# Attention of a graph layer: ScalarE makes the one-hot matrix of one edge tile in four, in two operations

## The chip, the core and the metric

The kernel runs on one core of a Trainium2 chip. The core has five engines, each with its own instruction queue: TensorE (PE in the profile; PEld are its weight loads), VectorE (DVE), ScalarE (ACT), GpSimd (POOL) and SyncE (SP). They meet only at semaphores. SyncE's and GpSimd's queues issue DMA transfers here. The metric is the device time of one execution in microseconds (us); the time of the kernel before is the median of three runs, 3039.3 us.

## The reference, cut to what matters

The program has two graph layers and two feed-forward layers over 3125 nodes of 256 values and 50000 edges. The change is in the first graph layer, an attention over edges with four heads of 64:

```python
scores = jnp.einsum('ehd,ehd->eh', Q[dst], K[src] + 0.2 * rel[:, None, :]) / D ** 0.5
seg_max = jax.ops.segment_max(scores, dst, num_segments=N)
ex = jnp.exp(scores - seg_max[dst])
denom = jax.ops.segment_sum(ex, dst, num_segments=N)
w = ex / denom[dst]
agg = jax.ops.segment_sum(w[:, :, None] * V[src], dst, num_segments=N)
```

A later layer sums messages over the same edges by the same destinations.

## The kernel before

An earlier stage sorts the edges by destination into tiles of 128 edges; all edges of a tile go to one group of P = 125 nodes. A step is U = 4 tiles, and `build_attention` runs STEPS = 104 of them. Eight steps (CS = 8) are a chunk, over which the largest score of each node is found by scans.

The sum over the edges of a tile is a matrix product: `hot`, 128 edges by 125 nodes, is one where the edge goes to the node, and `msg` holds the weighted values. `hot` is made by comparing a row of numbers 0 to 124 (`m.iota`) with the place of each edge's destination in its group (`m.rec[..., R_LO]`, -1 for an edge that is only padding). Two buffers of `hot` alternate by step. Each is also stored to HBM (`hot_d`), from where the later layer loads it.

What each engine does in its pass `now` (engines are apart by up to a pass; LAG = 10):

- VectorE (from L1270): `make(now + 2)` (L1149) turns a row of node and relation numbers, `rowb`, loaded by SyncE and spread over all partitions, into the transposed one-hot matrices `ht`; `modify(now)` (L1161) adds the relations to the keys of three tiles; `one_hot(now - LAG)` (L1182) makes `hot` for all four tiles; `multiply` (L1170) and `total` (L1175) make the scores; four `add`s (L1194) bring the products of earlier steps into `agg`. In two passes of each chunk it has scans and small operations besides.
- ScalarE (from L1039): `weighted(now - LAG)` scales the values of four tiles, a head at a time (16 activations at L1028), and ends with L1030, which counts `s_wv`. Ahead of the last tile stands `lift(now + 1)` (L1036), which takes the keys of one tile from PSUM after TensorE's relations.
- TensorE (from L1122): `queries(now + 1)` (L1062), the first half of `aggregate(now - LAG - 1)` (L1091), `relations(now + 1)` (L1074 to L1080), the second half of `aggregate`. `aggregate(v)` waits for `s_hot` and for `s_wv` of v.
- GpSimd: gathers keys and values of the edges' sources by indirect DMA (L995), four per step; it waits for `modify` of three steps earlier.
- SyncE (L1002 to L1011): for s, first the load of `rowb` for step s, then the store of `hot` for v = s - KEEP, where KEEP = LAG + 3 = 13. Its queue runs in order:

```python
sp.dma_start(rowb[s % R][:, :], m.rows_d[s:s + 1, :].to_broadcast([128, 2 * W])).then_inc(s_row[s % R], 16)
v = s - KEEP
if v >= 0:
    sp.wait_ge(s_hot, v + 1)
    sp.dma_start(m.hot_d[v], hot[v % 2]).then_inc(s_kept[v % 2], 16)
```

So the store of v, made in VectorE's pass v + 10, stands ahead of the load of the row v + 14, which `make` takes in pass v + 12. `one_hot(v)` waits until the aggregation of v - 2 has read the buffer (`s_mm`) and its store has landed (`s_kept`).

Of the kernel before, what the change touches and what calls it, by code (L numbers as in the profile page):

```python
# [12 lines left out]
ALU = mybir.AluOpType  # L13
ACT = mybir.ActivationFunctionType
# [11 lines left out]
P = 125  # L26
# [5 lines left out]
EP = 128  # L32
U = 4
# [5 lines left out]
R_SRC, R_LO, R_TYPE, R_VEC, R_DST = 0, 1, 2, 3, 6  # L39
# [860 lines left out]
def build_attention(nc, m, room):  # L900
# [4 lines left out]
    with ExitStack() as ctx:  # L905
        sem = Sems(nc, ctx)
# [5 lines left out]
        def part(n):  # L912
            used[0] += n
            return room[:, used[0] - n:used[0]]
# [8 lines left out]
        hot = [part(U * P).rearrange("p (u n) -> p u n", u=U) for _ in range(2)]  # L923
# [30 lines left out]
        s_prod = sem("a_prod")  # L954
        s_sum = sem("a_sum")
        s_hot = sem("a_hot")
        s_wv = sem("a_wv")
        s_mm = sem("a_mm")
        s_add = sem("a_add")
# [5 lines left out]
        s_kept = [sem(f"a_kept{b}") for b in range(2)]  # L965
# [9 lines left out]
        def lanes(s):  # L975
            return slice(s % LANE_STEPS * U, s % LANE_STEPS * U + U), s // LANE_STEPS % PLACES
# [4 lines left out]
        @block.gpsimd  # L981
        def _(pool):
            for s in range(STEPS):
                if s >= LANE_STEPS:
                    pool.wait_ge(s_kmod, s - LANE_STEPS + 1)
                    pool.wait_ge(s_rel, s - LANE_STEPS + 1)
                    pool.sem_inc(s_go, 1)
                behind = s - LANE_STEPS * (PLACES - 1)
                if behind >= 0:
                    pool.wait_ge(s_wv, behind + 1)  # L990
                    pool.sem_inc(s_go, 1)
                lane, place = lanes(s)
                for u in range(U):
                    t = s * U + u
                    pool.indirect_dma_start(  # L995
                        out=strip[:, lane.start + u, place:place + 2, :].rearrange("p a d -> p (a d)"), out_offset=None,
                        in_=m.kv_d[:, :], in_offset=bass.IndirectOffsetOnAxis(ap=m.src[:, t:t + 1], axis=0)
                        ).then_inc(s_kv[s % R], 16)

        @block.sync  # L1000
        def _(sp):
            for s in range(STEPS + KEEP):  # L1002
                if s < STEPS:
                    if s >= R:
                        sp.wait_ge(s_ht, s - R + 1)
                    sp.dma_start(rowb[s % R][:, :], m.rows_d[s:s + 1, :].to_broadcast([128, 2 * W])
                                 ).then_inc(s_row[s % R], 16)
                v = s - KEEP
                if v >= 0:
                    sp.wait_ge(s_hot, v + 1)  # L1010
                    sp.dma_start(m.hot_d[v], hot[v % 2]).then_inc(s_kept[v % 2], 16)  # L1011
            for b in range(2):
                sp.wait_ge(s_kept[b], 16 * len(range(b, STEPS, 2)))

        @block.scalar
        def _(act):
            def weighted(s):
                c, k, b = s // CS, s % CS, s % 2
                lane, place = lanes(s)
                w = sc[c % 3]  # L1020
                if s >= 2:
                    act.wait_ge(s_mm, U * (s - 1))
                act.wait_ge(s_w, c + 1)
                for u in range(U):
                    if u == U - 1 and s + LAG + 1 < STEPS:
                        lift(s + LAG + 1)
                    for h in range(H):
                        act.activation(msg[b][:, u, h, 0:HD], strip[:, lane.start + u, place, h * HD:(h + 1) * HD],  # L1028
                                       ACT.Copy, scale=w[:, k * U + u, h:h + 1])
                act.activation(msg[b][:, :, :, HD], w[:, k * U:k * U + U, :], ACT.Copy).then_inc(s_wv, 1)  # L1030

            def lift(s):
                act.wait_ge(s_rel, s + 1)
                if s >= 2:
                    act.wait_ge(s_sum, s - 1)
                act.activation(kmod[s % 2][:, lifted[s % 2], :].rearrange("p (h d) -> p h d", h=H), ps_k, ACT.Copy).then_inc(s_lift, 1)  # L1036

            lift(0)
            for now in range(STEPS + LAG):  # L1039
                c = now // CS - 1  # L1040
                if now % CS == 1 and 0 <= c < NC:
                    act.wait_ge(s_link, LINKS * c + 4)
                    act.activation(fac[:, :], ps_f[:, :], ACT.Exp).then_inc(s_fac, 1)
                if now >= LAG:
                    weighted(now - LAG)
                elif now + 1 < STEPS:
                    lift(now + 1)
                if now % CS == 1 and 0 <= c < NC:
                    act.wait_ge(s_ch, CHAIN * c + LESS)
                    act.activation(sc[c % 3][:, :, :], sc[c % 3][:, :, :], ACT.Exp).then_inc(s_w, 1)  # L1050
# [93 lines left out]
        def _(dve):  # L1144
# [33 lines left out]
            def one_hot(s):  # L1178
                if s >= 2:
                    dve.wait_ge(s_mm, U * (s - 1))  # L1180
                    dve.wait_ge(s_kept[s % 2], 16 * (s // 2))
                dve.tensor_tensor(hot[s % 2][:, :, :], m.iota[:, None, 0:P].to_broadcast([EP, U, P]),  # L1182
                                  m.rec[:, s * U:s * U + U, R_LO:R_LO + 1].to_broadcast([EP, U, P]), ALU.is_equal
                                  ).then_inc(s_hot, 1)

            def add(s, u, tiles):
# [83 lines left out]
            for now in range(STEPS + LAG + 2):  # L1270
                c, k, v = now // CS - 1, now % CS, now - LAG - 1
# [11 lines left out]
                if 0 <= now - LAG < STEPS:  # L1283
                    one_hot(now - LAG)
# [1567 lines left out]
def build_l0(nc, m, a, x_room, rows, vec, half):  # L2852

    with ExitStack() as l1:
        def sb(name, shape, dt=F32):
            return l1.enter_context(nc.sbuf_tensor(name, shape, dt))

        m.hsel = sb("hsel", [128, H])
        m.tsel = sb("tsel", [128, CT])
        m.hsel_t = sb("hsel_t", [H, 128])  # L2860
        m.link = x_room[0:H, NT * D - 2 * T:NT * D].bitcast(BF16).rearrange("h (c t) -> h c t", c=4)
        m.cross = sb("cross", [H, 2, NC])
        m.cut = sb("cut", [128, NC * 128 + 1], BF16)
        m.rel_b = sb("rel_b", [NREL, 3, HD], BF16)
        m.q = sb("q", [P, NT, 3, D], BF16)
        build_sort(nc, m, a, x_room, rows, vec, half)
        build_reload(nc, m, a)
        build_links(nc, m)
        build_attention(nc, m, x_room)
# [89 lines left out]
```

## Time and profile before

| what | value |
|---|---|
| median of three runs | 3039.3 us (3036.06 to 3039.64) |
| the profiled execution | 3041.3 us, its span 3039.5 us |
| busy over the span | TensorE 79%, VectorE 73%, ScalarE 48%, GpSimd 48% |
| the one-hots in the attention (L1182) | 747.2 to 1364.4 us of the span, 104 of them |

The span is the time from the first instruction to the last one. A busy share over the whole span is an average of stages with different limits, so the rows below are of the attention alone. "Plain" is a step without the chunk's work. In a row of the timeline stand the start in us, the duration in us, the engine and the line; SPq is SyncE's queue, where the duration is that of the issue and not of the transfer. q0 is the DMA queue of GpSimd's gathers, q1 that of SyncE's transfers.

### The profile page before, as it was taken

What the parts mean: (1) busy time and instruction counts of PE and PEld (TensorE: products, weight loads), DVE (VectorE), ACT (ScalarE), POOL (GpSimd) and SP (SyncE); (2) the same over time, 40 slices, a digit from 0 to 9 for tenths busy, and PEclk for the clock granted to TensorE, in tenths of its full rate; (3) what the DMA queues carried; (4) which work ended last, traced back from release to release, by engine and by line L of the source; (5) the groups of instructions that cost most, each with busy time, mean ns of one, the idle gap of its engine ahead of it and who ended that gap; (6) DMA issues with size and microseconds to landing.
All of it is one profiled execution on the core that took longest, in us unless ns stands there. A gap on an engine that the chain in (4) does not pass through costs nothing. (4 is left out here: it accounts for less than half of the span.)

```text
span 3039.5 us, 47963 instructions
## 1 busy us (share of the span) xinstructions
PE 2393.4 (79%) x13547; PEld 1762.7 (58%) x13547; DVE 2212.1 (73%) x5444; ACT 1443.9 (48%) x5253; POOL 1448.4 (48%) x1404
## 2 busy tenths in 40 slices
PE   6335455426888888872699799999999699999997
PEld 3223233224555555542477667777777587899996
DVE  8977777728999999976879499999999730222221
ACT  1001000002776767683322399999999412233332
POOL 0577777707666666610000276666665016234342
PEclk9966666658999999986799899999999789999998
DMA  5223333378888878845000577777777441322223
GB/s 123 70 64 98 97 87 92 88 36 260 266 251 260 253 250 258 250 109 128 1 1 1 150 225 217 219 216 221 215 220 194 116 157 18 94 38 37 38 36 68
DMA packets 288299, 419.68 MB, mean 138 GB/s; under 512 B 118888, under 2 KB 200652, under 8 KB 287721
## 3 DMA queue, kind: packets, MB, share of 16 engines
q0 software_dynamic: 91456, 234.61, 27.6%
q1 hardware_dynamic: 167218, 180.43, 21.4%
q10 hardware_dynamic: 29366, 1.56, 0.9%
q8 instruction: 117, 1.92, 0.3%
q14 instruction: 142, 1.16, 0.1%
HBM read 358.58 MB, written 61.03 MB: 138 GB/s over the span
## 5 line engine op out<-in xcount | busy, mean ns | idle before, releaser
L1370 POOL DMA_INDIRECT g_rows<-h_d,src x416 | 419.1, 1008 | 615.2 <-POOLq L74 419.2
L995 POOL DMA_INDIRECT a_strip<-kv_d,src x416 | 403.6, 970 | 287.5 <-issue 140.0
L330 POOL DMA_INDIRECT rec_d<-o_rec_in,o_place x392 | 392.7, 1002 | 214.4 <-issue 112.9
L1028 ACT ACTIVATE x<-a_strip,x 128x64 f32<-128x64 f32 x1664 | 417.4, 335 | 19.5 <-PE a_psv L1091 16.5
L1091 PE MATMUL a_psv<-x 128*125 128x260 f32 x832 | 268.1, 429 | 60.1 <-DVE agg L1194 49.5
L1469 PE MATMUL g_psa<-g_msg,g_hot 128*125 128x256 f32 x832 | 233.1, 404 | 4.8 <-ACT g_hot L1420 3.5
L2541 DVE TENSOR_TENSOR e_w1s<-e_psy,e_room 128x256 f32<-128x256 f32 x56 | 23.8, 425 | 289.6 <-PE e_psy L2744 289.6
L1091 PEld LDWEIGHTS a_psv<-x 128*125 128x125 f32 x832 | 146.4, 199 | 132.4 <-DVE agg L1194 97.9
L2635 POOL DMA_INDIRECT x_d<-e_w1s,e_listed x56 | 111.8, 1997 | 224.1 <-DVE e_w1s L2543 216.1
L2732 PE MATMUL e_psh<-e_w1s,e_h_t 128*128 128x128 f32 x1792 | 209.3, 275 | 0.0
L1469 PEld LDWEIGHTS g_psa<-g_msg,g_hot 128*125 128x125 f32 x832 | 141.0, 189 | 115.3 <-DVE agg L1515 82.2
L2744 PE MATMUL e_psy<-e_w,e_w2s 128*128 x896 | 204.3, 382 | 4.4 <-DMA e_w<-in_L_ffn_W2p 4.4
L2732 PEld LDWEIGHTS e_psh<-e_w1s,e_h_t 128*128 128x128 f32 x1792 | 204.6, 192 | 0.2
L1062 PE MATMUL a_psq<-q,a_ht 125*128 x1248 | 181.7, 290 | 16.2 <-DVE a_ht L1149 15.6
L1194 DVE TENSOR_TENSOR agg<-agg,a_psv 125x260 f32 x416 | 172.1, 414 | 21.8 <-PE a_psv L1091 18.5
L2814 ACT ACTIVATE e_w2s<-e_psh,e_b 128x128 f32<-128x128 f32 x448 | 128.2, 368 | 122.0 <-PE e_psh L2732 122.0
L2744 PEld LDWEIGHTS e_psy<-e_w,e_w2s 128*128 128x128 f32 x896 | 167.2, 192 | 25.4 <-issue 4.6
L1515 DVE TENSOR_TENSOR agg<-agg,g_psa 125x256 f32 x416 | 168.0, 404 | 6.9 <-PE g_psa L1469 5.5
L377 ACT ACTIVATE q<-o_qf 125x256 bf16<-125x256 f32 x75 | 31.0, 414 | 290.3 <-DVE o_qf L642 170.7
L1062 PEld LDWEIGHTS a_psq<-q,a_ht 125*128 125x128 bf16 x1248 | 124.0, 100 | 73.5 <-issue 35.1
L416 PE MATMUL o_ps_base<-o_terms,o_lo_hot_t 125*128 125x26 bf16 x782 | 37.5, 182 | 159.9 <-DVE o_terms L554 159.9
L1415 ACT ACTIVATE g_msg<-g_vec,g_en 128x192 f32<-128x192 f32 x416 | 155.5, 459 | 0.0
(445 smaller groups left out, 5589.1 us busy)
## 6 DMA issues: line engine op xcount, KB each, us to landing
a_row<-rows_d SPq DMA_DIRECT2D x104, 256.0 KB
hot_d<-x SPq DMA_DIRECT2D x104, 250.0 KB, 3.9
g_hot<-hot_d SPq DMA_DIRECT2D x104, 250.0 KB, 4.2
o_row<-dst_rows_d SPq DMA_DIRECT2D x98, 256.0 KB, 3.9
o_row_lo<-lo_rows_d SPq DMA_DIRECT2D x98, 128.0 KB, 4.6
e_w<-in_L_ffn_W1p SPq DMA_DIRECT2D x8, 1024.0 KB
e_w<-in_L_ffn_W2p SPq DMA_DIRECT2D x8, 1024.0 KB
a_strip<-kv_d,src POOLq DMA_INDIRECT x416
```

The source lines that it names most:

```text
L330: pool.indirect_dma_start(out=m.rec_d[:, :], out_offset=bass.IndirectOffsetOnAxis(ap=place[s % RP][:, u:u + 1], axis=0), in_=rec_in[:, U * ...
L995: pool.indirect_dma_start(out=strip[:, lane.start + u, place:place + 2, :].rearrange("p a d -> p (a d)"), out_offset=None, in_=m.kv_d[:, : ...
L1028: act.activation(msg[b][:, u, h, 0:HD], strip[:, lane.start + u, place, h * HD:(h + 1) * HD], ACT.Copy, scale=w[:, k * U + u, h:h + 1])
L1062: last = pe.matmul(ps_q[b][:, u, :], ht[b][0:P, u * EP:(u + 1) * EP], m.q[:, j, k, :], start=k == 0, stop=k == 2)
L1091: pe.matmul(ps_v[u % 2][:, 0:H * HW], hot[b][:, u, :], msg[b][:, u, :, :].rearrange("p h d -> p (h d)"), start=True, stop=True).then_inc(s ...
L1194: dve.tensor_tensor(agg, agg, ps_v[u % 2][:, 0:H * HW], ALU.add).then_inc(s_add, 1)
L1370: pool.indirect_dma_start(out=rows[r][:, u, 64:576], out_offset=None, in_=m.h_d[:, :], in_offset=bass.IndirectOffsetOnAxis(ap=m.src[:, s * ...
L1415: act.activation(msg[s % RM][:, u, 64:256], vec[b][:, u, :], ACT.Copy, scale=en[s % 3][:, u:u + 1])
L1469: last = pe.matmul(ps_a[k][:, u % 2, :], hot[s % RH][:, u, :], msg[s % RM][:, u, :], start=True, stop=True)
L1515: dve.tensor_tensor(m.agg[:, j, :], m.agg[:, j, :], ps_a[u // 2][:, u % 2, :], ALU.add).then_inc(s_sum, 1)
L2732: last = pe.matmul(ps_h[b][:, c * EP:(c + 1) * EP], own[b][:, k, c * 128:(c + 1) * 128], xt[b][:, k, :], start=k == 0, stop=k == 1)
L2744: last = pe.matmul(ps_y[b][:, 0:D], ht[b][:, c, :], w2[:, e, c, :], start=c == 0, stop=c == NF - 1)
```

## The change

VectorE compares three tiles instead of four. The `hot` of the fourth tile is made by ScalarE inside `weighted`: after the first tile's activations, the absolute value of place minus number (Abs), and after the second tile's, Relu of one minus that, which is one where they are equal and zero elsewhere, as both are whole numbers. The Abs waits until the store of the buffer's last use has landed; the Relu waits for the Abs by a new semaphore, `s_far`. TensorE needs no new wait, since `s_wv` comes after both. SyncE's store of `hot` waits for `s_wv` besides `s_hot`.

```diff
@@ build_attention, sync
                     sp.wait_ge(s_hot, v + 1)
+                    sp.wait_ge(s_wv, v + 1)
                     sp.dma_start(m.hot_d[v], hot[v % 2]).then_inc(s_kept[v % 2], 16)
@@ weighted, scalar
                 for u in range(U):
+                    if u == 1:
+                        act.wait_ge(s_kept[b], 16 * (s // 2))
+                        act.activation(hot[b][:, U - 1, :], m.iota[:, 0:P], ACT.Abs, scale=-1.0,
+                                       bias=m.rec[:, s * U + U - 1, R_LO:R_LO + 1]).then_inc(s_far, 1)
+                    if u == 2:
+                        act.wait_ge(s_far, s + 1)
+                        act.activation(hot[b][:, U - 1, :], hot[b][:, U - 1, :], ACT.Relu, scale=-1.0,
+                                       bias=m.ones[:, 0:1])
                     if u == U - 1 and s + LAG + 1 < STEPS:
                         lift(s + LAG + 1)
@@ one_hot, vector
-                dve.tensor_tensor(hot[s % 2][:, :, :], m.iota[:, None, 0:P].to_broadcast([EP, U, P]),
-                                  m.rec[:, s * U:s * U + U, R_LO:R_LO + 1].to_broadcast([EP, U, P]), ALU.is_equal
+                few = U - 1
+                dve.tensor_tensor(hot[s % 2][:, 0:few, :], m.iota[:, None, 0:P].to_broadcast([EP, few, P]),
+                                  m.rec[:, s * U:s * U + few, R_LO:R_LO + 1].to_broadcast([EP, few, P]), ALU.is_equal
                                   ).then_inc(s_hot, 1)
```

## Rows read from the trace of the kernel before

**Rows 1.** The page's first line.

```profile
span 3039.5 us, 47963 instructions
```

**Rows 2.** Busy time by stretch: two plain steps, then six steps of the tail.

```profile
core 0: us, PE busy (x) PEld busy (x) DVE busy (x) ACT busy (x) POOL busy (x), PEclk, DMA share, GB/s
1003.79:1009.24 5.45, 4.88 (x34) 3.25 (x34) 5.45 (x11) 4.13 (x18) 2.50 (x3) 1.00 0.89 263
1009.24:1014.69 5.45, 5.00 (x34) 3.25 (x34) 5.45 (x11) 4.32 (x19) 4.02 (x5) 1.00 0.76 228
...
1341.44:1364.99 23.55, 15.95 (x48) 8.16 (x48) 14.00 (x31) 23.55 (x103) 0.00 (x0) 0.93 0.18 66
```

**Rows 3.** Groups by line, 740 to 1380 us: busy us, mean ns, idle before.

```profile
L995 POOL DMA_INDIRECT a_strip<-kv_d,src x372 | 361.0, 970 | 207.2 <-issue 128.4 <-DVE x L1161 78.7
...
L1194 DVE TENSOR_TENSOR agg<-agg,a_psv 125x260 f32 x416 | 172.1, 414 | 21.8 <-PE a_psv L1091 18.5 <-DVE agg L1194 2.1 <-issue 0.5
...
L1170 DVE TENSOR_TENSOR x<-x,a_psq 128x1024 f32<-128x1024 f32 x95 | 114.8, 1208 | 0.1
...
L1182 DVE TENSOR_TENSOR x<-iota,rec 128x500 f32<-128x500 f32 x104 | 69.5, 668 | 0.0
```

**Rows 4.** Timeline of a plain step, and the start of the second after it.

```profile
1003.79 0.47 DVE L1149 TENSOR_SCALAR a_ht<-a_row,part 128x1024 bf16<-128x1024 bf16 x1
...
1004.66 2.97 ACT L1028 ACTIVATE x<-a_strip,x 128x64 f32<-128x64 f32 x12 [0.55 <-PE a_psv L1091]
...
1005.72 0.66 DVE L1182 TENSOR_TENSOR x<-iota,rec 128x500 f32<-128x500 f32 x1
...
1006.41 0.32 SPq L1011 DMA_DIRECT2D hot_d<-x  x1
1006.77 0.43 SPq L1006 DMA_DIRECT2D a_row<-rows_d  x1
...
1007.66 0.70 PE L1080 MATMUL a_psr<-a_strip,ident 128*128 128x256 f32 x2
...
1008.40 0.38 ACT L1036 ACTIVATE x<-a_psr 128x256 f32<-128x256 f32 x1 [0.77 <-PE a_psr L1080]
...
1009.64 0.22 ACT L1030 ACTIVATE x<-x 128x16 f32<-128x16 f32 x1
...
1014.69 0.47 DVE L1149 TENSOR_SCALAR a_ht<-a_row,part 128x1024 bf16<-128x1024 bf16 x1
```

**Rows 5.** SyncE's queue over a chunk's long steps: the stores of the one-hot.

```profile
1022.76 0.32 SPq L1011 DMA_DIRECT2D hot_d<-x  x1
...
1030.44 0.32 SPq L1011 DMA_DIRECT2D hot_d<-x  x1
...
1038.66 0.32 SPq L1011 DMA_DIRECT2D hot_d<-x  x1
```

**Rows 6.** DMA queues, packets, MB: 1011.4-1012.2, 1012.2-1013.2, 1017.4-1018.0, 1042.1-1043.1 us.

```profile
q1 hardware_dynamic: 4, 0.01, 2.0%
...
q0 software_dynamic: 49, 0.15, 90.8%
...
q1 hardware_dynamic: 2, 0.00, 1.0%
...
q1 hardware_dynamic: 33, 0.05, 19.1%
```

**Rows 7.** The store of the one-hot (L1011), issue to landing, all 104.

```profile
DMA to landing us min/median/max: 2.2/3.9/9.3
```

**Rows 8.** Timeline of the later graph layer: four activations of 128x125.

```profile
1853.73 1.27 ACT L1420 ACTIVATE g_hot<-g_hot,g_rz 128x125 f32<-128x125 f32 x4
```

**Rows 9.** Timeline of the tail: ScalarE's activations of two steps.

```profile
1353.21 3.91 ACT L1028 ACTIVATE x<-a_strip,x 128x64 f32<-128x64 f32 x16
...
1357.13 3.91 ACT L1028 ACTIVATE x<-a_strip,x 128x64 f32<-128x64 f32 x16
```

**Rows 10.** ScalarE's groups: the later graph layer's only table load.

```profile
L1400 ACT ACT_TABLE_LOAD x1 | 1.3, 1283 | 0.0
```

More of the change, by code:

```diff
@@ L956, in build_attention @@
         s_hot = sem("a_hot")
+        s_far = sem("a_far")
         s_wv = sem("a_wv")
```

## The prediction

> **What bounds the kernel now.** The change touches one stage, the attention, so I read that stage and not the shares of the whole span. First, busy time by stretch: in two plain steps of 5.45 us VectorE is busy all 5.45, while ScalarE has 4.13 and 4.32, TensorE 4.88 and 5.00, at a granted clock of 1.00, the higher of its two levels [rows 2]. So VectorE sets the plain step, and TensorE's clock has no part in it. Second, the groups by line: the one-hot (L1182) takes 0.67 us of every step [rows 3]. Third, the timeline of one step, for what follows what: VectorE starts a step with `make` at 1003.79; ScalarE starts `weighted` at 1004.66, gets through three of four tiles in 2.97 us and then idles until TensorE's relations end at 1007.66 + 0.70 = 1008.36; `lift`, the fourth tile and the short L1030 bring it to 1009.86. SyncE issues the store of the one-hot at 1006.41, 0.02 us after VectorE has made it, and the next row load 0.36 us behind it [rows 4]. Fourth, the last ten steps, which have no queries left: there ScalarE is busy 23.55 of 23.55 us and VectorE 14.00 [rows 2], and `weighted` starts every 3.92 us [rows 9]. VectorE binds the body, ScalarE the tail.
>
> **Part 1, VectorE makes 375 columns, not 500.** From 260 to 1024 columns its elementwise operations go from 414 to 1208 ns [rows 3]: 1.04 ns a column. 125 columns fewer are 0.13 us. VectorE has no idle in a plain step, so this is on the path: the step goes from 5.45 to 5.32. One-hots run from step 10 on, and the last 12 of 104 are in the stretch that VectorE doesn't bind: 92 x 0.13 = 12.0 us gained, if nothing else ends the step. Below 5.32 there is little left: GpSimd's gathers need (361.0 + 207.2 - 78.7) / 372 = 1.32 us each, where 78.7 of the idle was waiting for VectorE, so 5.26 for four [rows 3].
>
> **Part 2, ScalarE gets Abs and Relu.** The nearest row is an activation of the same 128x125 float32 shape with one operand per partition: four in 1.27 us, so 0.32 each and 0.64 for the two [rows 8]. Bounds: 0.25 each, as the 64-column ones here (2.97 / 12), and 0.4, the time of one taken alone with little overlap. In the body they stand ahead of `lift`, where ScalarE idles: the three tiles would end at 1007.63 + 0.64 = 1008.27, still before 1008.36 [rows 4]. So the body pays nothing; its cover is 0.09 us, and what exceeds that delays L1030 by as much. ScalarE's own work per step becomes 3.92 + 0.38 for `lift` + 0.64 = 4.94 us, under 5.32 [rows 4, 9]. In the tail there is no cover: nine back-to-back steps x 0.64 = 5.7 us lost (4.5 to 7.2).
>
> The Trainium skill (ScalarE: Activation LUTs, Rules for kernel authors) says to give relu and additions to VectorE, which is faster per element. The trace agrees on the price, 0.13 against 0.64 us, and in the body the idle ScalarE hides it; by the rule alone the whole 104 steps would lose, by the rows only the tail does.
>
> **Part 3, waits that should cost nothing.** Abs waits for the store of two steps earlier. That store would be issued 6.1 us after its step's start and the buffer is wanted two steps plus 1.9 us after that start, 12.5: 6.4 us for a landing of 3.9 in the median and 9.3 at most [rows 7]. Queued behind Abs are two tiles and `lift`, for which TensorE's next relations and VectorE's `modify` wait; a landing near the maximum would cost some 3 us once. Relu waits for Abs, but four activations lie between them.
>
> **Part 4, the wait on SyncE, which is the costly one.** The store of one-hot v now also waits for `s_wv`, the end of the whole `weighted(v)`. Queued behind it on SyncE is the row load for four steps ahead, which VectorE's `make` takes two steps later. In the step above the store moves from 1006.41 to 1009.89 and the row load from 1006.77 to 1010.25 [rows 4]. The `make` that needs the row started at 1014.69 [rows 4], and with two shorter steps would start at 1014.43. That leaves 4.18 us from issue to landing.
>
> What does a row load take? The page has no landing time for it, so I bound it by the packets of SyncE's queue q1 [rows 6]. Of the load issued at 1006.77 packets are still moving in 1011.4 to 1012.2, and after that only the gathers' queue moves: 4.6 to 5.4 us. Of the load issued at 1012.23 the last two packets come after 1017.4: 5.2 or more. Where VectorE's long step lets the gathers rest, the load issued at 1039.02 ends within 1042.1 to 1043.1: 3.1 to 4.1. I take 5.3, from the plain steps, because DMA there is 0.76 to 0.89 busy [rows 2] and a step that gets a little longer doesn't change that much. So the row comes x = 5.3 - 4.18 = 1.1 us late; the bounds are 0 (4.1) and 2.0 (6.2, a queue busier than in these two steps).
>
> How often is x paid? The end of L1030 releases the row load, that releases `make` two steps later, and that step and the next lead to the relations, `lift` and L1030 three steps on: the loop spans three steps, so x is paid once in three, unless a long step gives it room. Of eight steps two or three are long, by 2.2 to 2.8 us, for the chain work of a chunk: the store's issues lie 7.68 and 8.22 us apart there [rows 5], not 5.45. That leaves six steps of eight in the tight loop, so two payments a chunk. Row loads 14 to 103 stand behind such a store: 90 loads, 11.25 chunks, 22.5 payments, 22.5 x 1.1 = 25.2 us (0 to 45).
>
> The Trainium skill (DMA: Bandwidth & Descriptors, Anatomy of one DMA) gives 2.0 us plus bytes over 436 GB/s, measured on GpSimd's queue. For the store and the load behind it (506 KB) that is an estimate of 3.2 us, and the row would be in time. The trace differs: the store alone takes 3.9 us in the median [rows 7], and both together 4.4 even where the gathers rest.
>
> **Sum.** -12.0 + 5.7 + 25.2 = +18.9 us. The profiled execution took 3041.3 us (span 3039.5 [rows 1] and 1.8 around it), 2.0 above the median of the three runs, 3039.3. So 3060.2 on its scale and 3058.2 on that of the median.
>
> **The rivals.** *In time:* the row load takes under 4.2 us at its new place, because the gathers happen to rest there. Then only parts 1 and 2 count: 3039.3 - 12.0 + 5.7 = 3033.0. It decides at a landing of 4.2 us. For it speak the 3.1 to 4.1 us in the long steps, and that a stalled VectorE makes the gathers wait too, since they wait for `modify`; against it that it needs those rests in plain steps, where DMA is busy throughout. Chance 0.18.
>
> *ScalarE binds:* the two operations cost more than the 5.32 - 4.30 = 1.02 us that a plain step has. With a table load of 1.28 us [rows 10] each way, 2.56 + 0.64 = 3.20 us a step, ScalarE would need 7.50: +2.05 over 5.45 in 57 plain steps and 3.20 in nine tail steps, 117 + 29, so 3185. Against it: the later stage alternates Exp, Copy and Relu and loads a table once at its Exp line [rows 10]; Abs alone isn't in the trace. Chance 0.05. The skill's ScalarE page (Table sets) says that cheap functions, abs among them, lie in every set.
>
> *Something else is late*, the store that Abs waits for or a `lift` delayed by more than its 0.09 us of cover: 0.2 us in each of 57 plain steps on top of the forecast, 3070. Chance 0.05.
>
> **How the numbers follow.** The forecast has 0.72; its own range is x from 0.4 to 2.0, that is +2.7 to +38.7 and 3042 to 3078. For 8 in 10 the in-time case must be in: 3032 at the low end, and 3082 at the high end for a wider activation in the tail. Within 0.2% (6.1 us), about what a measurement of this kernel can tell from no change, is 3033.2 to 3045.4. Slower: 0.67 of the forecast, the 0.05 and most of the last 0.05: 0.75. Within: 0.05 of the forecast and half of the in-time case, which lies on the border: 0.15. Faster: 0.10.
>
> **What the profile would show.** Right: L1182's line at some 0.54 us; two new activations of 0.3 to 0.4 us and no table load; the store's issue following L1030 by under 0.1 us, not the one-hot; VectorE idle ahead of `make` by some 1 us in two plain steps of three or less in each, ended by a DMA; plain steps averaging near 5.7 us; 0.64 us more between tail steps. Wrong: plain steps of 5.32 with no idle ahead of `make` (the row is in time), or ScalarE without idle in the body.

## The result, and the profile after

The changed kernel takes 3078.0 us in the median of four runs (3072.9 to 3084.3), beside 3037.8 for the kernel before: a ratio of 1.0136, with an interval of 1.0123 to 1.0150. That is 40.2 us slower. The forecast was slower by 18.9 us, 3058.2; the direction held, the size is off by more than a factor of two. The profiled execution took 3082.2 us, with a span of 3080.4, so 40.9 more than the span of before [rows 1].

Groups by line of the kernel after, from 740 to 1420 us, in the columns of [rows 3]:

```profile
L1193 DVE TENSOR_TENSOR x<-iota,rec 128x375 f32<-128x375 f32 x104 | 56.5, 543 | 1.1 <-DMA hot_d<-x 1.1
L1159 DVE TENSOR_SCALAR a_ht<-a_row,part 128x1024 bf16<-128x1024 bf16 x93 | 47.8, 514 | 49.9 <-DMA a_row<-rows_d 45.1 <-PE a_psr L1090 4.5
...
L1033 ACT ACTIVATE x<-x,ones 128x125 f32<-128x125 f32 x104 | 39.9, 384 | 0.0
L1029 ACT ACTIVATE x<-iota,rec 128x125 f32<-128x125 f32 x104 | 39.9, 383 | 0.0
```

The one-hot fell from 668 to 543 ns and from 69.5 to 56.5 us in all, as it should [rows 3]. The second row is the loss: VectorE now stands idle for 45.1 us ahead of `make`, waiting for row loads. Before, no `make` waited for one. Who holds the load back is seen in the view of the waits, of SyncE's queue in 740 to 1440 us and then of VectorE (the columns are the total, how often, the longest):

```profile
SPq L1012 <- ACT x L1040: 590.6, 104, 17.7
```

```profile
DVE a_ht L1159 <- DMA a_row<-rows_d: 45.1, 39, 2.8
```

All 104 stores now wait for the last activation of `weighted` (L1040), and 39 times VectorE waits for the row load behind such a store. One such wait, in SyncE's and VectorE's timelines:

```profile
1236.75 0.32 SPq L1013 DMA_DIRECT2D hot_d<-x  x1
1237.11 0.60 SPq L1007 DMA_DIRECT2D a_row<-rows_d  x1
...
1242.41 0.47 SPq L1007 DMA_DIRECT2D a_row<-rows_d  x1
...
1249.44 0.43 SPq L1007 DMA_DIRECT2D a_row<-rows_d  x1
```

```profile
1235.91 0.49 DVE L1159 TENSOR_SCALAR a_ht<-a_row,part 128x1024 bf16<-128x1024 bf16 x1
...
1243.42 0.49 DVE L1159 TENSOR_SCALAR a_ht<-a_row,part 128x1024 bf16<-128x1024 bf16 x1 [2.10 <-DMA a_row<-rows_d]
...
1248.74 0.48 DVE L1159 TENSOR_SCALAR a_ht<-a_row,part 128x1024 bf16<-128x1024 bf16 x1
```

The step that nothing holds up is 1243.42 to 1248.74, 5.32 us, the value forecast. In the step ahead of it VectorE had finished at 1241.32 and stood 2.10 us until the load issued at 1237.11 had landed.

**Where the 40.9 us are.** The one-hot gives back 125 ns in each of the 92 steps that VectorE bounds, 11.5 us; of the 13.0 in all, the rest lies in the tail, which ScalarE bounds. So 45.1 of row waits, -11.5 of the one-hot and +5.2 in the tail (below) make 38.8. Of the 2.1 left, VectorE's operations may account for some: `make` went from a mean of 487 ns to one of 514, and its other large groups by 5 to 8 ns apiece. That share wasn't measured by itself.

### The profile page after: what moved, and what is told of

Its sections match the earlier page's. It is cut to its first block and busy times, and to the rows that moved or that the text cites. A ratio compares the mean times of both kernels' runs of the same rounds, so it can differ in the third digit from the quotient of the medians.

```text
span 3080.4 us, 48275 instructions
## 1 busy us (share of the span) xinstructions
PE 2412.1 (78%) x13547; PEld 1763.5 (57%) x13547; DVE 2204.9 (72%) x5444; ACT 1502.4 (49%) x5461; POOL 1441.3 (47%) x1404
## 5 line engine op out<-in xcount | busy, mean ns | idle before, releaser
L1038 ACT ACTIVATE x<-a_strip,x 128x64 f32<-128x64 f32 x1664 | 436.9, 335 | 30.9 <-PE a_psv L1101 28.4
L1101 PE MATMUL a_psv<-x 128*125 128x260 f32 x832 | 282.8, 444 | 87.3 <-DVE agg L1205 73.7
```

The lines of the kernel that those rows point to most:

```text
L1101: pe.matmul(ps_v[u % 2][:, 0:H * HW], hot[b][:, u, :], msg[b][:, u, :, :].rearrange("p h d -> p (h d)"), start=True, stop=True).then_inc(s ...
```

## The experiments

Two theories stood at first. *Q*: the loss is the row load that stands on SyncE's queue behind a store that now waits for ScalarE. *S*: the two new activations lengthen the step by themselves. Once Q held, the question was why the loss is twice the forecast. *M*: the mean lateness of a load is what counts, paid twice a chunk, as in the forecast. *V*: the loads' times are spread; a late one is paid in full and an early one gives nothing back. (The 48.6 us that some of the expectations start from is all idle time ahead of `make`; 45.1 of it ended with a row load.)

**The row load ahead of the store (keep14).**

```diff
-        KEEP = LAG + R
+        KEEP = LAG + R + 1
```

> The changed kernel, but SyncE issues the row load of step v + 14 ahead of the store of one-hot v instead of behind it, so no row load waits for ScalarE any more within its step. Theory Q (the loss is the row load queued behind the store that now waits for ScalarE): VectorE's idle ahead of make, 48.6 us in the body of the changed kernel, goes to under 5, plain steps take 5.32 us, and what is left is -12.0 us on VectorE and some +5 in the tail: 3029 to 3035 beside 3037.8 before. Rival S (the two added ScalarE operations, or a slower TensorE, delay the step by themselves): the row waits go but the steps stay long, and over 3050 remains.

Measured: 3034.4 us beside 3036.9, a ratio of 0.9998 (0.9988 to 1.0008). The waits of VectorE's `make`, 740 to 1440 us, have no DMA among them any more:

```profile
DVE a_ht L1159 <- PE a_psr L1090: 4.4, 8, 1.2
```

SyncE's stores still wait for ScalarE, every one of them:

```profile
SPq L1012 <- ACT x L1040: 534.9, 104, 9.7
```

So a row load still stands behind such a store, but behind that of the step before: the edit gives each load a whole step more of lead. With both activations and the added wait in place, that alone takes away the whole loss. Q holds, S falls. The median lies at the upper end of what was expected, and by the ratio the gain isn't distinguishable from none; Part 3 of the next section says where the rest is.

**The wait alone, without the shared one-hot (wait_only).** The kernel before with one line:

```diff
                     sp.wait_ge(s_hot, v + 1)
+                    sp.wait_ge(s_wv, v + 1)
```

> The kernel before, in which VectorE makes all four tiles and ScalarE none, with the one added wait of SyncE's store on the end of weighted. Theory Q: the wait alone costs nearly all of it. A step has 5.45 instead of 5.32 us, so a load of 5.13 us in the mean comes 0.8 us late instead of 1.1; 20 to 35 us slower than before, 3058 to 3073, with no loss in the tail. Rival S: within 5 us of before.

Measured: 3069.3 us, 1.0118 (1.0101 to 1.0135), 32 us slower than before. No operation was moved, and most of the loss is there.

```profile
DVE a_ht L1150 <- DMA a_row<-rows_d: 24.0, 26, 3.2
```

**The store released by `lift` (rel_lift).**

```diff
-                    sp.wait_ge(s_wv, v + 1)
+                    if v + LAG + 1 < STEPS:
+                        sp.wait_ge(s_lift, v + LAG + 2)
+                    else:
+                        sp.wait_ge(s_wv, v + 1)
```

> The changed kernel, with the store released by the end of lift, 1.1 us before the end of weighted and after both new operations (in the last ten steps, without a lift, by the end of weighted as in the change). A load of the mean 5.13 us then arrives as it is wanted. Theory M (only the mean lateness counts, paid twice a chunk): no row waits are left, 3031 to 3036. Theory V (loads differ by some 0.8 us either way, and those that are late are paid while those that are early give nothing back): 10 to 25 us of row waits stay, 3042 to 3056.

Measured: 3060.7 us, 1.0080 (1.0063 to 1.0096), above both ranges. The waits, then the landing time of the row loads as far as the profile tells it (here and below for one of the three row buffers, 35 of 104 loads):

```profile
DVE a_ht L1162 <- DMA a_row<-rows_d: 28.5, 25, 2.6
```

```profile
DMA to landing us min/median/max: 3.9/4.7/6.8
```

A load issued 5.4 to 5.7 us after its step's start and landing 4.7 later comes at 10.1 to 10.4, where two steps of 5.32 want it at 10.64. The 35 loads are faster than the rest: by the semaphores' updates in the trace, the median of all 90 loads behind a store is 5.2, which comes at 10.6 to 10.9. Either way 65 of the 90 loads were in time. M allows for 0.3 us in each of 22.5 payments at most, some 6 us; 28.5 us of waits are there. By the same updates the 25 late loads took 6.3 us in the mean and the others 4.9, and the late ones weren't issued later in their steps. Two neighbouring loads show how. SyncE's queue and VectorE:

```profile
957.93 0.43 SPq L1007 DMA_DIRECT2D a_row<-rows_d  x1
...
963.05 0.43 SPq L1007 DMA_DIRECT2D a_row<-rows_d  x1
```

```profile
964.76 0.50 DVE L1162 TENSOR_SCALAR a_ht<-a_row,part 128x1024 bf16<-128x1024 bf16 x1 [1.41 <-DMA a_row<-rows_d]
```

The load of 957.93 took 6.8 us and stopped VectorE for 1.41; the next one wasn't waited for. V holds in kind against M. Its size was off as well: it had 25 us of row waits and 3056 at most, and all four executions took longer than that. (The profiled one, with its 28.5 us, is the slowest of them, 3067.5.)

**The store released by the Relu (rel_relu).** A new semaphore counted by the Relu takes the place of `s_wv`:

```diff
-                    sp.wait_ge(s_wv, v + 1)
+                    sp.wait_ge(s_near, v + 1)
...
-                                       bias=m.ones[:, 0:1])
+                                       bias=m.ones[:, 0:1]).then_inc(s_near, 1)
```

> The changed kernel, with the store released by the Relu itself, some 2.5 us before the end of weighted. A load has 6.7 us then, and 9 of 10 in the changed kernel took under 6.3. Theory M and theory V both: nearly no row waits, under 5 us, 3030 to 3036. Rival S (the ScalarE operations delay the step): over 3050.

Measured: 3036.5 us, 1.0003 (0.9993 to 1.0013).

```profile
DVE a_ht L1160 <- DMA a_row<-rows_d: 4.2, 7, 1.1
```

So with the point of release the waits go 4.2 us (the Relu), 28.5 (`lift`), 45.1 (the end of `weighted`). From `lift` to the end of `weighted` is 1.07 us, and the waits grow by 16.6: 15.5 a us, where the forecast had 22.5 payments. The number of waits goes 7, 25, 39. So they begin well before the typical load is late, and at the end of `weighted` there are more of them than 22.5.

**The row load first, under the same wait (row_first).**

```diff
-        KEEP = LAG + R
+        KEEP = LAG + R + 1
...
+                    if s >= KEEP:
+                        sp.wait_ge(s_wv, s - KEEP + 1)
                     sp.dma_start(rowb[s % R][:, :], ...)
```

> The changed kernel, but SyncE issues the row load ahead of the store of the one-hot, and both wait for the end of weighted. So the wait is the change's own, and only the 250 KB of the store no longer stand ahead of the row on the queue. If the wait alone counts, the row waits stay at 45 us or more and 3075 to 3080 is seen. If what stands ahead of the row counts too, the load takes about 1.3 us less (some 3.8 instead of 5.1 in the median), row waits fall to 15 to 35 us and the time to 3045 to 3065.

Measured: 3058.0 us, 1.0067 (1.0048 to 1.0086).

```profile
DVE a_ht L1161 <- DMA a_row<-rows_d: 19.9, 31, 1.8
```

```profile
DMA to landing us min/median/max: 3.1/5.0/6.1
```

The time lies in the range of the second reading, but the load didn't become shorter as that reading said: 5.0 us in the median, not 3.8. It starts 0.36 us earlier, and the slow loads are less slow: by the semaphores' updates for all 90 loads, the mean went from 5.2 to 4.9 us, the ninth tenth from 6.3 to 5.8 and the longest from 9.7 to 6.1. This run alone doesn't say which of the two, the start or the slow loads, gained the 25 us.

**What the loads share the DMA engines with (light_gather, tiny_gather, tiny_store2).** The changed kernel with smaller gathers from step 18 on, and with a small store:

```diff
-                        out=strip[:, lane.start + u, place:place + 2, :].rearrange("p a d -> p (a d)"), out_offset=None,
-                        in_=m.kv_d[:, :],
+                        out=(... if s < LANE_STEPS * PLACES else strip[:, lane.start + u, place, :]), out_offset=None,
+                        in_=m.kv_d[:, :] if s < LANE_STEPS * PLACES else m.kv_d.rearrange("n (a d) -> (n a) d", a=2),
```

In tiny_gather the last two are `strip[..., place, 0:16]` and `d=16`. In tiny_store2:

```diff
-                    sp.dma_start(m.hot_d[v], hot[v % 2]).then_inc(s_kept[v % 2], 16)
+                    sp.dma_start(m.hot_d[v][0:16], hot[v % 2][0:16]).then_inc(s_kept[v % 2], 16)
```

> The changed kernel, in which from step 18 on each gather brings 256 values a row instead of 512 (the keys are left out and stay those of earlier steps; as many instructions, half the bytes). Theory V says that loads come late because the gathers' packets share the DMA engines with them: the spread of the row loads shrinks, their ninth tenth falls from 6.3 to under 4.5 us, and the row waits from 48.6 to under 12 us. Rival (the row load and the store need their 5 us whatever the gathers do): row waits of over 35 us remain.

> The changed kernel, in which from step 18 on each gather brings 16 values a row instead of 512 (as many instructions, a thirty-second of the bytes; what they bring is not the keys and values). If the gathers' packets make some row loads late, the ninth tenth of the loads falls under 4.5 us and the row waits from 48.6 to under 12. If the spread belongs to the store and the row load themselves, as halving the bytes suggested (row waits of 29.5), 20 to 30 us of row waits stay.

> The changed kernel, in which the store of the one-hot moves 16 of 128 partitions, with the same waits (the later layer loads other data in its place). If the 250 KB ahead of the row on the queue make it late, the load's median falls from 5.1 to under 4 us and the row waits to under 15. If the row load takes its time by itself, as its place ahead of the store suggested (a median of 5.0), the median stays over 4.5 and over 25 us of row waits stay.

Measured, one execution each: 3067.2, 3045.5 and 3038.3 us. The waits and the landings, of light_gather, tiny_gather and tiny_store2 in turn:

```profile
DVE a_ht L1160 <- DMA a_row<-rows_d: 26.8, 32, 4.0
```

```profile
DMA to landing us min/median/max: 3.8/4.7/7.1
```

```profile
DVE a_ht L1160 <- DMA a_row<-rows_d: 13.2, 15, 4.2
```

```profile
DMA to landing us min/median/max: 3.5/3.9/5.8
```

```profile
DVE a_ht L1159 <- DMA a_row<-rows_d: 10.2, 18, 1.3
```

```profile
DMA to landing us min/median/max: 3.2/4.2/6.2
```

These sums hide one thing. The edits begin with the gathers of step 18, which GpSimd issues from 779 us on, so the first row loads behind a store still met full gathers, as the gathers' queue in tiny_gather shows for 770 to 777 and for 785 to 795 us (packets, MB):

```profile
q0 software_dynamic: 396, 1.29, 64.0%
```

```profile
q0 software_dynamic: 128, 0.03, 3.5%
```

Two waits fall there in either run, 5.2 us in light_gather and 6.7 in tiny_gather. From 780 us on the changed kernel, light_gather and tiny_gather have, in turn:

```profile
DVE a_ht L1159 <- DMA a_row<-rows_d: 41.7, 35, 2.8
```

```profile
DVE a_ht L1160 <- DMA a_row<-rows_d: 21.5, 30, 2.4
```

```profile
DVE a_ht L1160 <- DMA a_row<-rows_d: 6.5, 13, 1.2
```

So half the gathers' bytes took away about half of the waits, between what V and its rival asked for, and a thirty-second left 6.5 us, under the first reading's bound of 12: the gathers' traffic makes most of the lateness. A small store left 10.2 of 45.1 over the whole attention, under its bound of 15, with a median of 4.2, not quite under 4; so the 250 KB ahead of the row load count too. Either one nearly gone leaves a load of about 4 us, which is in time in the median. The two shares don't add up to the whole, and what makes a single load late when one of them is nearly gone stays open.

**The control: the order alone, in the kernel before (before_keep14).** The same one-line edit of `KEEP`, in the kernel before.

> The kernel before with the row load ahead of the store, nothing else. No row load is waited for there, so every theory of mine says no change, within 3 us of before. If this is faster by 5 or more, part of what the runs with the row load ahead show is due to that order and not to the shared one-hot.

Measured: 3036.8 us, 0.9998 (0.9988 to 1.0007). The order, with its step of lead, gives nothing by itself; it only takes away what the wait costs.

**The tail given back to VectorE (keep14_tail).**

```diff
-        KEEP = LAG + R
+        KEEP = LAG + R + 1
+        SHARED = STEPS - LAG
...
-                    if u == 1:
+                    if u == 1 and s < SHARED:
...
-                    if u == 2:
+                    if u == 2 and s < SHARED:
...
-                few = U - 1
+                few = U - 1 if s < SHARED else U
```

> The row load ahead of the store, and in the last ten steps VectorE makes all four tiles and ScalarE none. By the sums: -11 us in the body as in the run with the row load ahead alone, and the 5 us of the tail saved: 3028 to 3031 beside 3037. If the tail isn't ScalarE's, 3033 to 3036 as without it.

Measured: 3028.2 us beside 3036.7, a ratio of 0.9966 (0.9955 to 0.9978). This is faster than both kernels. ScalarE's tail, the last activation of two neighbouring steps in the kernel after and in this one:

```profile
1386.26 0.21 ACT L1040 ACTIVATE x<-x 128x16 f32<-128x16 f32 x1
...
1390.76 0.21 ACT L1040 ACTIVATE x<-x 128x16 f32<-128x16 f32 x1
```

```profile
1348.85 0.21 ACT L1041 ACTIVATE x<-x 128x16 f32<-128x16 f32 x1
...
1352.77 0.21 ACT L1041 ACTIVATE x<-x 128x16 f32<-128x16 f32 x1
```

A step of the tail takes 4.50 us with the two activations and 3.92 without them.

## Why the prediction was right or wrong

**The bound.** That VectorE sets the body and ScalarE the tail was right: the body gained most of what VectorE was relieved of once nothing else stood in the way (8.5 us of some 12 in keep14_tail), and the tail lost what ScalarE was given.

**Part 1** was right: 11.5 us less on L1193 over the 92 steps that count, against 12.0, and the plain step at 5.32 us.

**Part 2** was right in place and size. The two activations take 383 and 384 ns, start 0.29 us ahead of what follows them, and cost 0.58 us a tail step against 0.64; nine such steps are 5.2 us against 5.7. The medians of keep14 and keep14_tail differ by 6.2. The Trainium skill (ScalarE: Activation LUTs, What ACT_TABLE_LOAD costs) gives some 280 ns plus 0.833 per column for an activation with its bias in a tile, an estimate of 384 for 125 columns; the trace agrees.

**Part 3** was nearly right. In the kernel after a store was waited for once, for 1.1 us. In keep14 VectorE stood 4.9 us ahead of three one-hots and ScalarE 3.6 us ahead of two Abs, much of it side by side, all between 1297 and 1336 us; of VectorE's share 2.5 us ended with the store and 2.4 with TensorE, behind the Abs of the same step. That is the "some 3 us once", paid twice. The in-time case, tail included, gains 6.3 us by the prediction's sum, keep14 gained 2.5 by the medians, and these waits are large enough for the 3.8 between.

**Part 4 named the right wait and the right load behind it, and mis-sized its term**: 25.2 us, where 45.1 were waited. One payment was as forecast, 45.1 / 39 = 1.16 us beside 1.1. It is the count that failed, 22.5 payments where VectorE waited 39 times, and two steps led to it.

The first is "What does a row load take?". One time, 5.3 us, stood there for all loads, close to the 5.2 that they took in the mean, and the bounds of 4.1 and 6.2 us became a range of the mean, not a spread from load to load. But VectorE waits for each late load and gets nothing back for an early one. The run with the store released by `lift` is what shows it: 65 of 90 loads in time, and 28.5 us of waits for the other 25.

The second is "the loop spans three steps". It spans two, less about half a microsecond. In VectorE's pass `make` stands ahead of `modify`, TensorE's relations of the same pass wait for `modify`, and `lift` and L1040 come behind them; so a late `make` holds up the row load that goes out in its own step. In the timelines of the result, the load of 1242.41 was issued 6.50 us after its step's `make` at 1235.91, and that of 1249.44 6.02 us after the late `make` of 1243.42. Of the 2.10 us that this one stood, all but 0.48 came back in the load for two steps later. Two payments a chunk was therefore too few even for loads of one length.

How much each of the two adds was measured by no run. As a calculation and not a run, on the step times of keep14: a loop of three steps gives 29 us of waits with 5.2 us for every load and 44 with the times of the single loads of the kernel after, in their order; a loop of two steps less half a microsecond gives 34 and 51. By that the spread is the larger share.

The forecast's own range ended at 3078, for loads of 6.2 us in the mean. That the median, 3078.0, lies there is luck, as the mean was 5.2. The upper end of the wider range, 3082, was meant for a wider activation in the tail, and that the median lies below it owes nothing to that reason either.

**The rival "in time"** is what keep14 makes of the change, 3034.4 for a forecast of 3033.0. **"ScalarE binds"** fell: its activations are cheap and ahead of `lift` it still waits for TensorE, 114.7 us over the attention. The estimate by the Trainium skill (DMA: Bandwidth & Descriptors, Anatomy of one DMA) of 3.2 us for the store and the load didn't hold: with the store cut to 16 partitions the load took 4.2 us in the median, and behind the whole store, with the gathers cut to a thirty-second, 3.9.

## What to carry to other kernels

A wait added to one DMA delays the DMAs behind it on its queue, as it did here on SyncE's: follow that queue to the next transfer and ask how far ahead of its use it is issued. Where the margin is of the size of the transfer's own time, take the longest transfers and not the median, since an engine pays for each late one. Then follow the delayed engine's own step to the next DMA that it releases on that queue, since the wait comes back there. The repair can be the order on the queue: here one step of `KEEP` is worth 43 us, and together with it, giving the tail back to the engine that idles there turns a loss of 40 us into a gain of 8.5.

## What the runs showed of the hardware that was not expected

TensorE's clock had no part in the forecast. In the kernel after it also fell in plain steps, which in the kernel before ran at the higher level where rows show them [rows 2]. Three neighbouring steps of the kernel after (columns as in [rows 2]):

```profile
1013.26:1019.51 6.25, 4.93 (x34) 2.86 (x33) 5.83 (x11) 5.47 (x23) 4.13 (x5) 1.00 0.86 277
1019.51:1025.72 6.21, 6.08 (x34) 4.17 (x34) 5.41 (x11) 3.71 (x15) 2.61 (x3) 0.73 0.75 243
1025.72:1033.26 7.54, 7.06 (x49) 4.60 (x48) 5.56 (x11) 7.37 (x31) 5.71 (x7) 1.00 0.75 232
```

In the middle one the granted clock is 0.73, a mix of the levels of 1.2 and 2.4 GHz, after TensorE had stood twice for VectorE, 0.70 and 0.76 us; that these made it fall isn't shown. The twelve queries took 2.70 us, against 1.74 in the next step:

```profile
1018.18 0.70 PE L1101 MATMUL a_psv<-x 128*125 128x260 f32 x2 [0.70 <-DVE agg L1205]
1019.64 1.19 PE L1101 MATMUL a_psv<-x 128*125 128x260 f32 x2 [0.76 <-DVE agg L1205]
1020.63 2.70 PE L1072 MATMUL a_psq<-q,a_ht 125*128 x12
...
1026.40 1.74 PE L1072 MATMUL a_psq<-q,a_ht 125*128 x12
```

So the relations, `lift` and the end of `weighted` come about 1 us later. The row load behind them went out at 1027.45, 7.94 us after its step's `make` instead of some 6.5, and VectorE waited 1.98 us for it. In this way one late step can bring the next. It was rare: from 740 to 1300 us the granted clock is 0.93, beside 0.94 before. How much of the 45.1 us it carries was not measured.
